# Attention walk of a graph network: four kept pairs of eight, a clamp on ScalarE, one score product of 24 columns

### What does this kernel compute?

```python
feat = (h @ W).reshape(N, H, D)                 # 6250 nodes, 4 heads of 64
el = jnp.einsum('nhd,hd->nh', feat, attn_l)
er = jnp.einsum('nhd,hd->nh', feat, attn_r)
e = jax.nn.leaky_relu(el[src] + er[dst], NEG_SLOPE)      # 200000 edges, sorted by dst
emax = jax.ops.segment_max(e, dst, num_segments=N)
ex = jnp.exp(e - emax[dst])
denom = jax.ops.segment_sum(ex, dst, num_segments=N)
alpha = ex / denom[dst]
msg = feat[src] * alpha[..., None]
rst = jax.ops.segment_sum(msg, dst, num_segments=N)
...
return h + out
```

### Which lines change?

Four positions of eight are kept instead of three, so 416 pairs are gathered ahead instead of 312, and 416 live instead of 520. The three products of 8 columns that were summed in PSUM become one of 24 columns, whose three parts VectorE sums in a reduction; the gathered parts are added in an operation of their own. VectorE's clamp of z to at most zero goes, and ScalarE takes -relu(-z) in its place: a Relu with scale -1, written in place, ahead of an Exp with scale -1.

```diff
-KEPT = (0, 3, 6)
+KEPT = (0, 2, 4, 6)
 LIVE = tuple(u for u in range(UN) if u not in KEPT)
...
-                banks_e = [psum[2 + u % 2][:, 0:16].rearrange("p (j h) -> p j h", j=2) for u in range(UN)]
+                banks_e = [psum[2 + u % 2][:, 0:48].rearrange("p (j k h) -> p j k h", j=2, k=3) for u in range(UN)]
...
                         def weights(i, u):
+                            z = zt[:, u % RB, :, 0:4]
                             act.wait_ge(s_z, UN * i + u + 1)
-                            act.activation(msg[:, u % RB, :, D:GW], zt[:, u % RB, :, 0:4], ACT.Exp).then_inc(s_w, 1)
+                            act.activation(z, z, ACT.Relu, scale=-1.0).then_inc(s_low, 1)
+                            act.wait_ge(s_low, UN * i + u + 1)
+                            act.activation(msg[:, u % RB, :, D:GW], z, ACT.Exp, scale=-1.0).then_inc(s_w, 1)
...
                         def score_sum(i, u):
 
 
+                            zsum = zt[:, u % RB, :, :]
                             dve.wait_ge(s_b, UN * i + u + 1)
+
+                            wait(dve, s_w, UN * i + u - RB + 1)
+                            dve.tensor_reduce(zsum, banks_e[u].rearrange("p j k h -> p j h k"), AX_X,
+                                              ALU.add).then_inc(s_c, 1)
+
+                        def score_left(i, u):
+                            zsum = zt[:, u % RB, :, :]
+                            dve.wait_ge(s_c, 2 * (UN * i + u) + 1)
                             if u in KEPT:
                                 dve.wait_ge(s_ld[u], 16 * (i + 1))
                             else:
                                 dve.wait_ge(s_g[u], 32 * (KROUNDS + i + 1))
-
-                            wait(dve, s_w, UN * i + u - RB + 1)
-                            dve.tensor_tensor(zt[:, u % RB, :, :], got[:, u, :, D:AW], banks_e[u], ALU.add).then_inc(s_c, 1)
+                            dve.tensor_tensor(zsum, zsum, got[:, u, :, D:AW], ALU.add).then_inc(s_c, 1)
 
                         def score_max(i, u):
-                            dve.wait_ge(s_c, 2 * (UN * i + u) + 1)
+                            dve.wait_ge(s_c, 2 * (UN * i + u) + 2)
                             dve.tensor_tensor(zt[:, u % RB, :, 0:4], zt[:, u % RB, :, 0:4], zt[:, u % RB, :, 4:8],
-                                              ALU.max).then_inc(s_c, 1)
-
-                        def score_clamp(i, u):
-
-                            z = zt[:, u % RB, :, 0:4]
-                            dve.wait_ge(s_c, 2 * (UN * i + u) + 2)
-                            dve.tensor_scalar(z, z, 0.0, None, ALU.min).then_inc(s_z, 1)
+                                              ALU.max).then_inc(s_z, 1)
...
                                 if one:
                                     messages(*one)
                                 if two:
-                                    score_max(*two)
+                                    score_left(*two)
                                 collect(i, u, tile(u))
                                 if two:
-                                    score_clamp(*two)
+                                    score_max(*two)
...
                             for j in range(2):
-                                for k in range(3):
-                                    last = pe.matmul(banks_e[u][:, j, :], onehot_t[:, u % RB, j, :],
-                                                     arena16[:, bass.ds(t * 24 + (parts_at + 8 * k), 8)],
-                                                     start=(k == 0), stop=(k == 2))
+                                last = pe.matmul(banks_e[u][:, j, :, :].rearrange("p k h -> p (k h)"),
+                                                 onehot_t[:, u % RB, j, :],
+                                                 arena16[:, bass.ds(t * 24 + parts_at, 24)], start=True, stop=True)
```

More of the change, by code:

```diff
@@ L653, in attend @@
                 tag, gw, mw = "gat_walk", AW, MW
-                s_oh, s_t, s_ht, s_b, s_z, s_w, s_m, s_a, s_acc, s_c, s_one = (
-                    sem(tag + "_" + n) for n in ("oh", "t", "ht", "b", "z", "w", "m", "a", "acc", "c", "one"))
+                s_oh, s_t, s_ht, s_b, s_z, s_w, s_m, s_a, s_acc, s_c, s_one, s_low = (
+                    sem(tag + "_" + n) for n in ("oh", "t", "ht", "b", "z", "w", "m", "a", "acc", "c", "one", "low"))
                 s_g = [sem(f"{tag}_g{u}") for u in range(UN)]
@@ L790, in walk_dve @@
                             score_sum(0, u)
+                            score_left(0, u)
                             score_max(0, u)
-                            score_clamp(0, u)
                         messages(0, 0)
```

### What did one profiled run look like?

How to read it: one execution, slowest core, us unless ns; L and a number is a source line. 1 busy time by engine, 2 the same in 40 slices (tenths; PEclk the granted TensorE clock), 3 DMA queues, 4 the chain that set the end, 5 groups by cost and what they waited for, 6 DMA issues and landing times. The chain is left out here.

```text
span 7676.3 us, 130342 instructions
## 1 busy us (share of the span) xinstructions
PE 5420.1 (71%) x37484; PEld 4396.6 (57%) x37485; DVE 3461.5 (45%) x10326; ACT 1739.0 (23%) x4242; POOL 2142.7 (28%) x2057
## 2 busy tenths in 40 slices
PE   2411115655577777777773896999989999549998
PEld 1200003333355555555553895888868888439997
DVE  5411117876666666666667455111241211532222
ACT  0200004667522222122122234000020000133332
POOL 2477770000155555555542220000000000042221
PEclk8655558977687888888785998999999999659999
DMA  3476671222244444344443563444412222436665
GB/s 118 120 211 195 193 203 76 91 89 99 100 115 114 114 117 115 111 113 116 112 111 104 170 182 94 156 157 149 163 67 93 100 92 93 145 110 183 179 183 167
DMA packets 448600, 1001.51 MB, mean 130 GB/s; under 512 B 56758, under 2 KB 314157, under 8 KB 428812
## 3 DMA queue, kind: packets, MB, share of 16 engines
q1 hardware_dynamic: 329116, 650.63, 26.2%
q0 software_dynamic: 112144, 268.88, 13.5%
q10 hardware_dynamic: 7200, 80.28, 2.5%
HBM read 713.64 MB, written 295.09 MB: 131 GB/s over the span
## 5 line engine op out<-in xcount | busy, mean ns | idle before, releaser
L683 POOL DMA_INDIRECT arena<-table,arena x1664 | 1675.5, 1007 | 2063.8 <-DVE arena L772 1631.9
L1277 PE MATMUL banks<-arena 128*128 128x256 bf16 x14700 | 1625.4, 273 | 24.8 <-DMA arena<-counts 24.8
L1277 PEld LDWEIGHTS banks<-arena 128*128 128x128 f16 x14700 | 1440.4, 98 | 206.0 <-DMA arena<-counts 25.6
L617 PE MATMUL banks<-arena 128*128 128x392 bf16 x2368 | 630.5, 420 | 1100.9 <-issue 778.1
L843 PE MATMUL banks<-arena 128*128 128x261 f32 x3328 | 1204.9, 495 | 190.9 <-DVE arena L772 104.6
L617 PEld LDWEIGHTS banks<-arena 128*128 128x128 bf16 x2368 | 340.4, 150 | 1390.5 <-issue 1349.6
L843 PEld LDWEIGHTS banks<-arena 128*128 128x128 f32 x3328 | 705.5, 235 | 307.5 <-DVE arena L772 114.3
L1896 POOL DMA_INDIRECT expert_in<-arena,slot x147 | 148.3, 1009 | 2243.2 <-DVEq L1837 2202.1
L1331 DVE TENSOR_TENSOR rings<-rings,banks 128x256 f32<-128x256 f32 x98 | 41.3, 421 | 1346.7 <-PE banks L1269 1346.7
L589 DVE TENSOR_TENSOR arena<-arena 128x1024 bf16<-128x1024 f16 x296 | 204.2, 690 | 958.1 <-remote 427.8
L2112 PEld LDWEIGHTS banks<-yt_ring,arena 128*128 128x128 f32 x5184 | 609.2, 193 | 15.6 <-DVE yt_ring L2001 4.2
(11 more groups left out here) (328 smaller groups left out, 5045.5 us busy)
## 6 DMA issues: line engine op xcount, KB each, us to landing
arena<-counts SPq DMA_DIRECT2D x100, 1568.0 KB, 6.6
arena<-in_L_ffn_W SPq DMA_DIRECT2D x114, 1024.0 KB, 5.1
edge_rows<-arena SPq DMA_DIRECT2D x312, 264.0 KB
arena<-edge_rows SPq DMA_DIRECT2D x312, 264.0 KB
counts<-arena ACTq DMA_DIRECT2D x50, 1568.0 KB, 5.1
arena<-in_L_ffn_w SPq DMA_DIRECT2D x64, 1024.0 KB
expert_in<-arena SPq DMA_DIRECT2D x25, 2028.0 KB, 12.4
arena<-table,arena POOLq DMA_INDIRECT x1664
```

The lines of the kernel that those rows point to most:

```text
L617: last = pe.matmul(psum_all[:, bass.ds(bank, KEYS)], oh_b[:, p // LB % (OR // LB), :, p % LB], oh_k[:, p // KB % (OR // KB), :, p % KB], s ...
L683: pool.indirect_dma_start(out=got[:, u, j, :], out_offset=None, in_=table0, in_offset=bass.IndirectOffsetOnAxis(ap=src_sb[:, 2 * pair + j: ...
L1277: last = pe.matmul(psum[u][:, 0:D], a_ring[:, u, a, :], parts[:, a, k, :], start=(a == 0 and k == 0), stop=(a == NT - 1 and k == 2))
```

### What were the times without the change?

| | |
|---|---|
| time, median of 3 runs | 7690.98 us (7687.97 to 7699.48) |
| the profiled execution | 7678.02 us, span 7676.3 us |
| first and last product that adds up messages in the walk (line 843) | 2070.4 and 4035.7 us |
| TensorE busy, loads of weights | 5420.1 us (71%), 4396.6 us (57%) |
| VectorE, ScalarE, GpSimd busy | 3461.5 us (45%), 1739.0 us (23%), 2142.7 us (28%) |
| mean granted TensorE clock, share of full speed | 0.831 |

### What was expected?

The prediction took VectorE's one-hot operation to pace the fill and TensorE's products, not gathers, to be partly on the walk's path: 7691 + 241 - 145 = 7787 us, said as 7785, range 7670 to 7870.

### What happened to the run time?

Change in run time: -2.3%.

The changed kernel takes 7509.99 us (median of 8 runs, 7497.17 to 7540.75), against 7689.48 us for the kernel before (8 runs): a ratio of 0.9771, 95% interval 0.9756 to 0.9786. It is 2.3% faster. The forecast was 1.2% slower.

The account below looks back on a forecast made before the run.

Parts of the forecast that it names:

- the later start: Fill before the walk: 208 more gathers prolong its crawl by 286 us, so the walk starts about 241 us later.
- the product and the clamp: Walk: two products for six save 243 us; 60%, 145 us, counted after ScalarE's second activation and VectorE's clamp-for-reduction trade.
- the moved gathers: Walk: gathers moved out of it into the fill were said to give little back; no time in the sum.
- The fill: Stretch before the walk, paced by VectorE's one-hot operation: 0.18 per us during the gathers, 1.15 afterwards; costs 241 us.
- Gathers were not its pace: Walk: GpSimd is idle nearly half of it, so its gathers were said not to set the walk's pace.

### Why was the prediction wrong?

The main cause of the result: the walk was held by GpSimd's live gathers, and the change takes one pair in five of them away and sets the rest apart. The walk is 441 us shorter (1965 to 1525 us) and starts 258 us later. With one of the two gathers of each live pair left out, so that its block keeps the rows that lay in the buffer, and nothing else changed, the kernel before walked in 1409 us instead of 1965. Four kept positions alone, in the kernel before, shortened the walk to 1632 us, by 334 us, and three kept positions put back in the changed kernel lengthened it from 1525 to 1804 us. The last two compare traces of different chips; from whole times, each as a ratio to the kernel before on its own chip, these steps come to 298 and 318 us.

On that scale, with the kernel before at 7689 us, the prediction's terms and the measured ones are these: the later start +241 predicted, +257 measured; the product and the clamp -145 predicted, -135 measured; the moved gathers nothing predicted, -298 measured. The measured terms add up by construction (to -176 us, as the ratio of 0.9771 does), and each is good to some 20 us.

**The fill: right.** The prediction read that the fill crawls while the kept pairs are gathered, and that 208 more gathers prolong the crawl by 286 us and put the walk's start back by 241 us. The gathers ended 287 us later, and the walk started 258 us later in the changed kernel and 257 us later with four kept alone. The rates before and after the gathers' end carried this term, although nothing in the program ties the fill to the gathers. Why the fill crawls was not tried and stays open.

**"Gathers were not its pace": wrong, and this is the step that failed.** The prediction took GpSimd's idle time, nearly half of the walk, as proof that its gathers cost the walk nothing, and gave the moved gathers no time of their own. They were worth some 300 us, and the run with half the live gathers took 556 us off a walk in which GpSimd was busy 52% of the time (464 of 900 us): an engine need not be the busiest to hold up the others. Nor were the data late: in the kernel before, worked out from the timelines of steps 20 to 97, VectorE first uses a pair's rows 11.7 to 13.1 us (medians of the five live positions) after the last gather of that pair has ended in the record. The Trainium skill (Perfetto Trace Analysis, "DMA Instruction — SWDGE (GPSIMD)") says that the recorded end of such a DMA is the end of making its descriptors, not of moving the data. The trace agrees: a gather recorded at 3020.26 to 3021.21 us had its software queue move 0.00 MB in 3020 to 3021 us, 0.03 in the next microsecond and 0.11 in the one after. That leaves some 10 us to spare.

What the gathers do cost is seen where several follow each other in a run. This is the timeline of the kernel before (start and duration in us; the bracket is the engine's idle time before and what ended it; GpSimd's gathers are line 683, TensorE's adding products 843, VectorE's collecting 784 and its first score operation 757, ScalarE's copy of the turned one-hot 722):

```profile
3052.00 0.95 POOL L683 DMA_INDIRECT arena<-table,arena  x1 [1.92 <-DVE arena L772]
...
3053.25 0.95 POOL L683 DMA_INDIRECT arena<-table,arena  x1 [0.31 <-issue]
3053.27 0.42 DVE L784 TENSOR_TENSOR arena<-arena,banks 128x261 f32 x1
3053.41 1.14 PE L843 MATMUL banks<-arena 128*128 128x261 f32 x4
...
3054.50 1.17 POOL L683 DMA_INDIRECT arena<-table,arena  x1 [0.30 <-issue]
...
3055.98 0.95 POOL L683 DMA_INDIRECT arena<-table,arena  x1 [0.30 <-issue]
3056.56 0.43 DVE L784 TENSOR_TENSOR arena<-arena,banks 128x261 f32 x1 [1.63 <-PE banks L843]
3057.80 0.37 ACT L722 CAST rings<-banks 128x256 bf16<-128x256 f32 x1 [0.49 <-DMA expert_in<-arena]
3057.87 0.17 DVE L757 TENSOR_TENSOR small<-arena,banks 128x16 f32<-128x16 f32 x1 [0.48 <-remote]
```

The adding product that starts at 3053.41 us ends at 3054.55 by its record, but VectorE collects its sum at 3056.56, after 1.63 us of idling, while the third and fourth gathers of a run are out. VectorE, then ScalarE, then TensorE wait for one another, and TensorE's clock falls.

The semaphore events of the traces tell on which side the time goes. TensorE raised the semaphore of this product at 3056.31 us, and VectorE started 0.24 us later. Of the adding products of the kernel before, 716 such events are recorded between 2100 and 4030 us. The median comes 15 ns after the product's recorded end, but 244 come more than 600 ns after it. In 221 of these the third gather of a run had been started by then, in the others the second; none is among the 264 products that ended at the first gather of a run, or with GpSimd idle for over 1 us. VectorE's semaphore behind its messages never came that late (636 events). In the changed kernel, where no run is longer than two gathers, none of 205 was late, and none of 427 with half the live gathers left out. With four kept alone and six products, where runs are as short, 56 of 578 were late, so the length of a run is not all. In all of these it is TensorE that is late, and not VectorE. The profile models the ends of products, so the product itself may have ended late; how a gather brings that about stays open.

The stretch of the pause by engine (TensorE's busy time comes first, the granted clock third from the end):

```profile
3054.00:3056.00 2.00, 2.00 (x17) 1.53 (x15) 0.93 (x4) 0.28 (x2) 1.39 (x3) 1.00 0.33 101
3056.00:3058.00 2.00, 0.16 (x3) 0.00 (x0) 0.96 (x5) 0.41 (x2) 0.93 (x1) 1.00 0.81 228
3058.00:3060.00 2.00, 1.63 (x9) 1.37 (x10) 2.00 (x8) 0.64 (x3) 0.95 (x1) 0.61 0.11 42
3060.00:3062.00 2.00, 2.00 (x13) 1.49 (x13) 1.17 (x7) 0.40 (x2) 1.27 (x2) 0.53 0.26 68
```

TensorE is busy 0.16 us of two (its pause lasts 2.2 us), and the granted clock goes from 1.00 to 0.61 and 0.53, close to its half level of 1.2 GHz. Over the walk the clock was 0.83 before and 0.96 after the change, and the adding product's median fell from 438 to 383 ns. The Trainium skill (TensorE: Matmul & The Clock Gate, Part 1) says that the half clock is the state of rest and that activity lifts it; the trace agrees, with these numbers. So this pause is paid twice, once as a pause and once at the half clock.

That runs matter was tested with the number of gathers held: in the changed kernel, with positions 0, 1, 4 and 5 kept so that live pairs stand side by side, the walk took 1674 us against 1525 with alternate positions, at the same number of gathers and of bytes, and 87 of 588 recorded semaphores came late, all with the fourth gather of a run started. That run moves the kept loads too, so that the runs of gathers alone cost the 149 us is not shown.

**The single product and the clamp: the sum about right, by luck in part.** The prediction counted 145 us for both: 60% of what two products in place of six would save, with the second activation on ScalarE and VectorE's reduction set against it. With four kept, the two together measured 135 us by the ratios (107 by the traces, 1632 to 1525), and with three kept 120 us on one chip (7640 to 7520). The parts were not as it said:

- With six products put back and the reduction left in, the walk took 57 us more (1582 us; 84 by the ratios). But the single product needs that reduction, an operation more on VectorE. On one chip, with four kept and the clamp on VectorE in both, the kernel took 7602 us with the six products and 7587 with the single product and its reduction. The two ratios' intervals overlap, so the product with its reduction is worth 15 us or nothing.
- Moving the clamp to ScalarE was the gain, and the prediction had set it against the gain. With the clamp back on VectorE, the walk took 100 us more (1624 us; 122 by the ratios). VectorE was busy 90% of the changed walk (1082 of 1200 us) and set its pace, so an operation of its chain is paid 832 times, while ScalarE waits 737 us of 1200 before its first activation and hides the second.

### What carries over to other kernels?

An engine's idle share does not clear it: a hand-over between two others can come late while it works, and the test is to halve its work, which here took 556 us off a walk in which it had been idle nearly half the time. Where gathers can't be moved, try to set the pairs that need them apart: it was worth 149 us here, at the same number of gathers. And look for the stretch in which the moved work lands: some 300 us won in the walk cost 257 us in the fill.

### What did the runs show of the hardware that was not expected?

- TensorE's sums were collected late beside runs of gathers: a product recorded as ended at 3054.55 us was collected at 3056.56 (kernel before), one at 3000.71 at 3002.50 (live pairs side by side), although VectorE was idle for 1.63 and 1.20 us ahead of it. TensorE's semaphores were late by more than 600 ns in 244 of 716 recorded cases of the kernel before; VectorE's were not.
- With live pairs side by side in the changed kernel, a gather took 0.94 us (median) as the first of a run of four and 1.40 as the third; in the kernel before the third took 0.96. What sets it was not tried.
- While the kept pairs were gathered and stored (DMA share 0.71), VectorE's one-hot operations of the fill went at 0.18 per us, and at 1.15 to 1.24 afterwards, with no dependence between the two in the program.
